# A graph kernel on one core: counting four tiles in one product, zero rows in the edge stage's products, and score tables with two buffers

## The diff under test

Three parts are put together. In `sort_edges`, one product takes the one-hots of four tiles, 128 columns by 128; the four wanted counts are the diagonal blocks of its result, which is copied once and folded by four products with pieces of an identity. In `edges_and_ranks`, the tiles `hot_line`, `base`, `parts` and the bias operands get 128 rows, those beyond the used ones set to zero once, and the products read all 128 rows. (Had 48, 25 and 3 rows.) In `score_tables`, the scaled rows and the table get two buffers, the rows of the next group are prepared ahead of the copies of this one, and ScalarE copies two of the four heads. Some semaphores are shared between stages.

```diff
@@ -146,7 +145,10 @@
         before = sb("before", [P, P], BF16)
         notbefore = sb("notbefore", [P, P], BF16)
         ones_row = sb("ones_row", [1, P], F32)
-        hist = ps("hist", [his, los])
+        hist = ps("hist", [FOUR * his, FOUR * los])
+        falls_ps = ps("falls_ps", [P, 1 + los])
+        hist_four = sb("hist_four", [FOUR * his, FOUR * los], F32)
+        ident = sb("ident", [P, P], F32)
         hist_sb = sb("hist_sb", [his, los], F32)
         line = {l.name: sb(l.name + "_line", [1, 8, l.bins], F32) for l in LISTS}
         line_i = {l.name: sb(l.name + "_linei", [1, l.bins], I32) for l in LISTS}
@@ -260,13 +266,15 @@
                 count_onehots(1, 1)
                 with dve.Fori(2, 15, 2) as i:
                     for k in range(2):
-                        dve.wait_ge(hot_used, (i + k - 1) * HG)
+                        dve.wait_ge(hot_used, i + k - 1)
                         count_onehots(i + k, k)
-                dve.wait_ge(hot_used, TILES)
-                dve.tensor_copy(hist_sb[:], hist[:]).then_inc(hist_done, 1)
-
                 dve.wait_ge(falls_done, 1)
-                dve.tensor_scalar(unsorted[:], falls_ps[0:1, :], 1.0, None, ALU.min).then_inc(flag_ready, 1)
+                dve.tensor_scalar(unsorted[:], falls_ps[0:1, 0:1], 1.0, None, ALU.min).then_inc(flag_ready, 1)
+                dve.wait_ge(hot_used, TILES // HG)
+                dve.tensor_copy(hist_four[:], hist[:]).then_inc(hist_copied, 1)
+                dve.wait_ge(hist_folded, 1)
+                dve.tensor_copy(hist_sb[:], falls_ps[0:his, 1:]).then_inc(hist_done, 1)
+
 
 
                 dve.wait_ge(line_in, 32)
@@ -391,21 +399,15 @@
             @block.tensor
             def _(pe):
 
-                def count_tile(k, t, first=False):
-                    return pe.matmul(hist[:], hot_hi[k][:, bass.ds(t, 1), :].squeeze(1), hot_lo[k][:, bass.ds(t, 1), :].squeeze(1), start=first, stop=False, skip_group_check=True)
-
                 def count_group(i, k, first=False):
                     pe.wait_ge(hot_ready, i * 4 + 4)
-                    for t in range(HU):
-                        ins = count_tile(k, t, first and t == 0)
-                    ins.then_inc(hot_used, HU)
-                    with pe.Fori(HU, HG - HU + 1, HU) as t:
-                        for j in range(HU):
-                            ins = count_tile(k, t + j)
-                        ins.then_inc(hot_used, HU)
+                    for t in range(0, HG, FOUR):
+                        ins = pe.matmul(hist[:], hot_hi[k][:, t:t + FOUR, :].rearrange("p t h -> p (t h)"), hot_lo[k][:, t:t + FOUR, :].rearrange("p t l -> p (t l)"),
+                                        start=first and t == 0, stop=False, skip_group_check=True)
+                    ins.then_inc(hot_used, 1)
 
                 pe.wait_ge(falls_ready, 1)
-                pe.matmul(falls_ps[:], ones[:], falls[:], start=True, stop=True).then_inc(falls_done, 1)
+                pe.matmul(falls_ps[:, 0:1], ones[:], falls[:], start=True, stop=True).then_inc(falls_done, 1)
                 count_group(0, 0, True)
                 count_group(1, 1)
                 with pe.Fori(2, 15, 2) as i:
@@ -413,6 +415,12 @@
                     count_group(i + 1, 1)
 
                 pe.wait_ge(consts, CONSTS)
+                pe.wait_ge(flag_ready, 1)
+                pe.wait_ge(hist_copied, 1)
+                for t in range(FOUR):
+                    ins = pe.matmul(falls_ps[0:his, 1:], ident[:, t * his:(t + 1) * his], hist_four[:, t * los:(t + 1) * los], start=(t == 0), stop=(t == FOUR - 1))
+                ins.then_inc(hist_folded, 1)
+
                 pe.wait_ge(line_ready, LINE_STEPS)
                 for l in LISTS:
@@ -513,9 +520,9 @@
     sb("sage2", [2 * D, D], stack=by_dst)
     sb("We", [P, P], stack=by_dst)
     sb("Wm", [P, P], stack=by_dst)
-    sb("We_bias", [BIAS_ROWS, J * D], BF16, stack=by_dst)
-    sb("Wm_bias", [BIAS_ROWS, J * D], BF16, stack=by_dst)
-    sb("ones_bias", [BIAS_ROWS, P], BF16, stack=by_dst)
+    sb("We_bias", [P, J * D], BF16, stack=by_dst)
+    sb("Wm_bias", [P, J * D], BF16, stack=by_dst)
+    sb("ones_bias", [P, P], BF16, stack=by_dst)
     sb("eps", [P, 1], stack=by_dst)
     sb("acc", [P, BY_DST.buckets, D + 1], stack=by_dst)
     sb("src_index", [P, TILES + RING // 2], I32, stack=by_dst)
@@ -870,14 +881,14 @@
         made_ready = sem("made_ready")
         stored = [sem(f"stored{k}") for k in range(2)]
         started = s["gather_started"]
-        s["gathers_begun"] = STARTED = s.get("gathers_begun", 0) + 1
+        s["gathers_begun"] = STARTED = s.get("gathers_begun", 0) + 9
 
         line = pair("line", [HL, J * P], BF16)
-        hot_line = [sb(f"hot_line{k}", [HL, J, P], F16) for k in range(4)]
+        hot_line = [sb(f"hot_line{k}", [P, J, P], F16) for k in range(4)]
         hot_hi = [sb(f"hot_hi{k}", [P, J, HI], BF16) for k in range(4)]
         hot_lo = [sb(f"hot_lo{k}", [P, J, LO], BF16) for k in range(4)]
-        base = pair("base", [HI, J + 1, LO])
-        parts = pair("parts", [HI, J + 1, 2, LO], F16)
+        base = pair("base", [P, J + 1, LO])
+        parts = pair("parts", [P, J + 1, 2, LO], F16)
         same = sb("same", [P, 4, P])
         before_in_tile = pair("before_in_tile", [P, J])
         chosen = sb("chosen", [P, J, 2, LO])
@@ -971,7 +982,7 @@
 
                 def count(v, r, turn):
                     before = s["src_start"][:] if known(v) and v == 0 else base[1 - r % 2][:, J, :]
-                    pe.matmul(base_ps, s["ident"][0:HI, 0:HI], before.unsqueeze(1).broadcast_to([HI, J + 1, LO]), start=True, stop=False, skip_group_check=True)
+                    pe.matmul(base_ps, s["ident"][:, 0:HI], before.unsqueeze(1).broadcast_to([P, J + 1, LO]), start=True, stop=False, skip_group_check=True)
                     for t in range(J):
                         ins = pe.matmul(base_ps[:, t + 1:, :], hot_hi[r % 4][:, t, :], hot_lo[r % 4][:, t, :].unsqueeze(1).broadcast_to([P, J - t, LO]),
                                         start=False, stop=(t == J - 1), skip_group_check=True)
@@ -992,7 +1003,7 @@
                     if not (known(v) and v == 0):
                         pe.wait_ge(place_step, (v - 1) * PLACE_STEPS + 1)
                     for t in range(J):
-                        ins = pe.matmul(found_ps[:, t], hot_line[r % 4][0:HI, t, :], parts[r % 2][:, t], start=True, stop=True)
+                        ins = pe.matmul(found_ps[:, t], hot_line[r % 4][:, t, :], parts[r % 2][:, t], start=True, stop=True)
                     ins.then_inc(found_ready, 1)
 
                 def flip(v, r, turn):
@@ -1037,6 +1048,8 @@
 
             @block.vector
             def _(dve):
+                for padded in hot_line + base + parts:
+                    dve.memset(padded[:], 0.0).then_inc(started, 1)
                 dve.memset(s["acc"][:], 0.0).then_inc(started, 1)
                 dve.wait_ge(started, STARTED)
 
@@ -1049,7 +1062,7 @@
                     dve.tensor_tensor(hot_lo[r % 4][:], s["src_lo"][:, cols].unsqueeze(2).broadcast_to([P, J, LO]),
                                       s["iota_b"][:, 0:LO].unsqueeze(1).broadcast_to([P, J, LO]), ALU.is_equal)
                     dve.wait_ge(line_loaded[r % 2], turn * (TURN * 16) + (r // 2 + 1) * 32)
-                    dve.tensor_scalar(hot_line[r % 4][:].rearrange("h j p -> h (j p)"), line[r % 2][:], s["line_ids"][0:HL, :], None, ALU.is_equal).then_inc(hots_ready, 1)
+                    dve.tensor_scalar(hot_line[r % 4][0:HL].rearrange("h j p -> h (j p)"), line[r % 2][:], s["line_ids"][0:HL, :], None, ALU.is_equal).then_inc(hots_ready, 1)
 
                 def places(v, r, turn):
                     c = Count(place_step, v * PLACE_STEPS)
@@ -1078,7 +1091,7 @@
 
                 def split(v, r, turn):
                     dve.wait_ge(rounded, v + 1)
-                    dve.scalar_tensor_tensor(parts[r % 2][:, :, 1, :], base[r % 2][:], UNIT, parts[r % 2][:, :, 0, :], ALU.mult, ALU.subtract).then_inc(parts_ready, 1)
+                    dve.scalar_tensor_tensor(parts[r % 2][0:HI, :, 1, :], base[r % 2][0:HI], UNIT, parts[r % 2][0:HI, :, 0, :], ALU.mult, ALU.subtract).then_inc(parts_ready, 1)
 
                 def compare(v, r, turn):
                     wait(dve, summed, v - 1)
@@ -1117,9 +1130,9 @@
             def _(act):
                 def copy_base(v, r, turn):
                     act.wait_ge(base_ready, v + 1)
-                    act.activation(base[r % 2][:], base_ps, ACT.Copy)
+                    act.activation(base[r % 2][0:HI], base_ps, ACT.Copy)
                     wait(act, found_ready, v - 1)
-                    act.activation(parts[r % 2][:, :, 0, :], base_ps, ACT.Copy, scale=UNIT).then_inc(rounded, 1)
+                    act.activation(parts[r % 2][0:HI, :, 0, :], base_ps, ACT.Copy, scale=UNIT).then_inc(rounded, 1)
 
                 def copy(v, r, turn):
                     act.wait_ge(flip_ready, v + 1)
@@ -1696,69 +1712,95 @@
```

(107 more changed lines are left out.)

## The program it belongs to

```python
def L0(x, edge_index, edge_attr, ...):            # edge features summed over dst, then an MLP
    agg = segment_sum(edge_attr, dst, N)
    h = relu(relu(concat([x, agg]) @ W0 + b0) @ W1 + b1) @ W2 + b2
    return layer_norm(h, ln_g, ln_b) + x
def L1(x, edge_index, ...):                       # twice: mean of h[src] over dst, two products
    ...
def L2(x, edge_index, edge_attr, ...):            # messages with edge features
    ea = silu(edge_attr @ We + be)
    msg = silu(maximum(x[src] + ea, 0.0) @ Wm + bm)
    out = segment_sum(msg, dst, N) + (1.0 + eps) * x
    ...                                           # graph norm, + identity, relu
def L3(x, node_sign_influence, src, tgt, ...):    # attention with 4 heads, grouped by src
    scores = einsum('ehd,ehd->eh', Q[src], K[tgt]) / sqrt_d * node_sign_influence[src][:, None]
    ...                                           # softmax over the edges of one src
    out = segment_sum(V[tgt] * attn[:, :, None], src, N)
    return out.reshape(N, H * D) @ Wo + bo
```

## Baseline

| | us |
|---|---|
| time, median of 3 | 13383.0 (13378.33 to 13402.91) |
| the profiled execution's own time | 13434.66 |
| its span | 13432.6 |
| TensorE busy (share) | 8026.2 (60%) |
| VectorE busy | 5838.6 (43%) |
| ScalarE busy | 1981.8 (15%) |
| GpSimd busy | 8850.7 (66%) |

### Its profile

How to read it: one execution, slowest core, us unless ns; L and a number is a source line. 1 busy time by engine, 2 the same in 40 slices (tenths; PEclk the granted TensorE clock), 3 DMA queues, 4 the chain that set the end, 5 groups by cost and what they waited for, 6 DMA issues and landing times. The chain is left out here.

```text
span 13432.6 us, 182915 instructions
## 1 busy us (share of the span) xinstructions
PE 8026.2 (60%) x42379; PEld 7014.6 (52%) x42380; DVE 5838.6 (43%) x20704; ACT 1981.8 (15%) x5191; POOL 8850.7 (66%) x9107
## 2 busy tenths in 40 slices
PE   4388888886333333533333366666665677777768
PEld 3276666664333333433333355555553577777767
DVE  3365655566222222322222253333335455555544
ACT  0011111111000000000000011111110244444443
POOL 0077777772777777477777737777770477777761
PEclk9955555556555555555555555555555677777778
DMA  0222222220111111111111112222221222222243
GB/s 8 31 57 55 56 55 55 56 56 17 26 26 26 26 26 26 25 26 26 26 26 26 26 38 50 50 50 50 50 48 33 56 53 53 52 52 52 53 46 25
DMA packets 832526, 534.85 MB, mean 40 GB/s; under 512 B 512698, under 2 KB 654312, under 8 KB 830827
## 3 DMA queue, kind: packets, MB, share of 16 engines
q0 software_dynamic: 279040, 233.47, 11.4%
q1 hardware_dynamic: 552954, 295.63, 8.3%
HBM read 439.75 MB, written 88.35 MB: 39 GB/s over the span
## 5 line engine op out<-in xcount | busy, mean ns | idle before, releaser
L1926 POOL DMA_INDIRECT att_got<-rows,att_idx x2064 | 1963.2, 951 | 595.8 <-issue 542.8
L936 POOL DMA_INDIRECT src_table<-l_row_window,l_at x1664 | 1894.5, 1139 | 548.5 <-issue 467.2
L1257 POOL DMA_INDIRECT l_got<-rows,l_window x1664 | 1673.8, 1006 | 503.8 <-issue 503.0
L1257 POOL DMA_INDIRECT l1a_ring<-rows,l1a_window x1664 | 1617.6, 972 | 503.9 <-issue 502.1
L1257 POOL DMA_INDIRECT l1b_ring<-rows,l1b_window x1664 | 1616.9, 972 | 503.8 <-issue 502.4
L1303 PE MATMUL l1a_total<-l1a_ring,l1a_onehot 128*128 x3520 | 807.4, 421 | 1389.8 <-DMA l1a_ring<-rows,l1a_window 1386.1
L1303 PE MATMUL l1b_total<-l1b_ring,l1b_onehot 128*128 x3520 | 807.4, 421 | 1379.5 <-DMA l1b_ring<-rows,l1b_window 1375.7
L1303 PEld LDWEIGHTS l1a_total<-l1a_ring,l1a_onehot 128*128 128x128 f32 x3520 | 767.2, 330 | 1430.0 <-issue 1430.0
L1303 PEld LDWEIGHTS l1b_total<-l1b_ring,l1b_onehot 128*128 128x128 f32 x3520 | 767.2, 330 | 1419.7 <-issue 1419.7
L1957 PE MATMUL att_flipped<-ident,att_got 128*97 128x128 f32 x2064 | 442.5, 351 | 693.1 <-DMA att_got<-rows,att_idx 604.6
L1332 DVE TENSOR_TENSOR l1a_onehot<-dst_local,iota_row 128x1024 f32<-128x1024 f32 x220 | 269.5, 1225 | 1310.4 <-PE l1a_total L1303 1309.8
(11 more groups left out here) (380 smaller groups left out, 14321.9 us busy)
## 6 DMA issues: line engine op xcount, KB each, us to landing
att_Tt<-T SPq DMA_DIRECT2D x2064, 32.5 KB
ea<-l_made SPq DMA_DIRECT2D x208, 256.0 KB
l_attr<-ea SPq DMA_DIRECT2D x208, 256.0 KB
l_ring<-in_edge_attr_dram SPq DMA_DIRECT2D x207, 256.0 KB
att_got<-rows,att_idx POOLq DMA_INDIRECT x2064
src_table<-l_row_window,l_at POOLq DMA_INDIRECT x1664
l1a_ring<-rows,l1a_window POOLq DMA_INDIRECT x1664, 2.5
l1b_ring<-rows,l1b_window POOLq DMA_INDIRECT x1664, 2.5
```

Source lines behind the costliest of these rows:

```text
L936: pool.indirect_dma_start(src_table, bass.IndirectOffsetOnAxis(ap=at[r % 2][:, t:t + 1], axis=0), row_window[r // HALF][:, r % HALF * J + ...
L1257: pool.indirect_dma_start(to(r)[:, t, 0:D], None, rows, bass.IndirectOffsetOnAxis(ap=at, axis=0)).then_inc(arrived[r % GB], 16)
L1926: pool.indirect_dma_start(got[k][:, t, 0:D], None, rows, bass.IndirectOffsetOnAxis(ap=idx[k][:, t:t + 1], axis=0)).then_inc(gathered[k], 16)
```

## A guess before measuring

Stage times add: TensorE bounds the counting, GpSimd's scatters the edge stage, waits slow the score tables. -203 - 30 + 5 = -228 us, with clock hope -240 us, gives 13,143 us, between 13,060 and 13,195 us.

## Timing with the edit

Change in run time: -1.7%.

| | before | after |
|---|---|---|
| time, median of 4 | 13391.49 us (13378.33 to 13402.91) | 13170.35 us (13162.88 to 13178.44) |
| the profiled execution's own span | 13432.6 us | 13172.7 us |
| TensorE busy | 8026.2 us (60%) | 7272.1 us (55%) |
| VectorE busy | 5838.6 us | 5796.6 us |
| GpSimd busy | 8850.7 us | 8836.2 us |

The ratio is 0.9829 with a 95% interval of 0.9817 to 0.9841: 213 to 245 us faster. The two profiled executions differ by 260 us, more than that, since the profiled one of before took 13434.66 us, above all the timed ones of the first row.

What follows compares the result with a forecast made beforehand.

Steps and rivals of the forecast that it cites:

- 324.1 us: Counting of the lists: old time of TensorE's 1664 products, 241.8 us busy plus 82.3 us of gaps.
- the 7.6 us ahead of the stage: Counting: VectorE's one-hots for one group, 7.6 us, added to 324.1 us for an old length of 331.7 us.
- hope for a better clock in two stages: Edge stage and score tables: a higher TensorE clock, taking the summed saving from 228 to 240 us.
- The zeroing: Edge stage: setting the buffers to zero adds about 5 us.
- some 14 us a group: Score tables: a group's time without waits for VectorE, from 16 us; 30 us saved, nearer 100 at full clock.
- The way to end slower: Edge stage: VectorE's shifted order makes 1664 scatters a fifth longer, adding 380 us, to 13,525 us; slower at all: chance 0.02.

## Afterwards

### Why the prediction was right, and where its terms were off

The main cause of the gain is the counting of the lists, where TensorE's products held up VectorE and no longer do: 104 narrow ones a group, most of them in a loop and 0.20 us apart, became 26 wide ones without a loop, 0.11 us apart. With the counting's part of the change alone, the kernel was 1.42% faster (interval 1.25 to 1.58%, some 190 us of 13,400), of 1.71% for all three parts. The score tables alone gave 0.47% (0.31 to 0.64%), the zero rows alone nothing (ratio 1.0007, 0.9998 to 1.0017). The three add up to some 1.8%, which fits the measured 1.59 to 1.83%. The forecast was 13,143 us, 240 us less than the 13,383 us it started from; measured were 13,170 us, 213 to 245 us less by the interval. That the total came so close is in part luck: the counting was put 10 us too high, the score tables 26 us too low, and 12 us were added for a better clock with no row behind them. By the profiled executions the stages add up to 260 us, by the medians the gain is 221 us.

**The counting: the right engine, 10 us too high, and the cost of a product laid to its size.** The forecast said that TensorE's 1664 small products set the pace before and VectorE's one-hots would after, for 203 us saved. The end of the counting came 192.8 us earlier, VectorE's idle time of 163.6 us ahead of its one-hots went to zero, and TensorE took 2.96 us for the 26 products of a group, in which it has 7.2 us. The term mis-sized was the old length of the stage, 324.1 us by adding busy and idle time of the products: first to last product takes 303.4 us in the trace. The rest is the wait for the very first one-hots (109.9 to 130.4 us), which I counted again as the 7.6 us ahead of the stage. VectorE's part was somewhat shorter than set as well, 111.1 us from first product to copy where the sum had 118 us, since its instructions overlap.

What the forecast didn't ask is why a small product cost 0.18 us. In each group of before, eight products stood ahead of a loop with fixed tiles, and 96 in a loop that picked the tile by its variable. A turn of eight took 1.25 us and 0.31 us more until the next, 0.20 us a product; the eight ahead of the loop, of the same 32 columns, added 0.21 us, 0.03 us apiece. In the trace each product of the loop but a turn's first has a register operation of 0.064 us just ahead of it, and each turn ends in a branch of 0.2 us; the written-out products of after have neither. By these rows the time went into the loop and the tile's address, and not into the product's size. If 104 narrow products in a row started as close as the eight do, which no run shows, they would by estimate take some 3 us a group, as the 26 wide ones do (2.96 us), and well under VectorE's 7.2 us. The change did both, writing out the loop and putting four tiles in one product. No run wrote out the loop alone, so their shares aren't measured and stay open; the first could have given the whole 193 us.

**The edge stage: right, and for the stated reason.** The forecast said that a faster TensorE wouldn't help since GpSimd issues scatters without a pause. The granted clock went from 0.50 to 0.65, TensorE's busy time from 420 to 360 us in 500 us, and the scatters, from first to last, took 2426 us in place of 2424 us. With half of the scatters left out, the stage took 2055 us without the zero rows and 1766 us with them, at a granted clock of 0.51 and 0.80: the zero rows gained 289 us once the scatters no longer bound the stage. What misled at first sight is that a gap of 0.3 us ahead of one scatter in eight is put down to VectorE. It is the same 0.3 us that all the others have, no wait; when GpSimd really waited, with half the scatters, it stood 3.9 us a group. With four buffers in place of two for the places that the scatters read, eight scatters still took 11.6 us, so the loop over their landing isn't the bound either. Why one scatter in each group takes 2.5 us and not 0.96 us stays open. By an estimate from these durations, its 1.5 us in 208 groups are some 300 us of this stage, more than the whole change gained. The "hope for a better clock in two stages", worth 12 us in the sum, named no price for either stage: in the edge stage it brought nothing, at the score tables 28 us. The zeroing, put at 5 us, took 2.5 us.

**The score tables: the mechanism right, the size half of it.** The forecast left the clock as it was and counted 30 us for the waits. It was 56 us in the full kernel and 59 us with the tables alone. Some 24 us of it is the pause for VectorE's scaled rows, 13 times 1.86 us, which is gone. Another 28 us is the clock: TensorE's busy time fell from 184.5 to 156.7 us for the same products, as the granted clock went from 0.60 over the stage to 0.70 and 0.80 in its middle and later stretches. So the step that missed was "some 14 us a group": with the pauses gone, the clock rose too, and a group in the fastest stretch takes 8.9 us. The Trainium skill ("TensorE: Matmul & The Clock Gate", section "What's actually happening") says that the clock is set by how busy the engine was shortly before. In this stage the trace agrees: before, TensorE was busy 38 to 42 us of each 50 us that the stage filled, at 0.53 to 0.67; with the tables' part alone it was busy 45.6 us of the first 50 us at 0.56, and then 44 to 45 us of 50 at 0.82 to 0.84. In the edge stage busy time alone doesn't explain it: there the clock rose with zero rows while busy time fell. Which of the three things (two buffers, rows prepared ahead, copies shared with ScalarE) did how much wasn't tried.

**The way to end slower,** scatters a fifth longer by VectorE's new order, did not come: their mean was 1140 ns, before 1139 ns.

### What to carry to other kernels

Before widening or speeding up an engine's work, look in that stage for an engine that has no gap longer than its own issue time; an engine busy for 84% of a stage, as TensorE here, may still not bound it. When small products are put together, the gain ends where the maker of their operands begins: its busy time per group is the floor, and first-to-last times are the safer measure of the old length than busy plus idle. Before making products larger, look at how far apart they start inside a loop and outside one: here 0.20 us and 0.03 us, so writing out the loop may be enough. A stage whose pauses go may gain as much again by the clock.

### What the runs showed of the hardware

The granted clock depends on more than how long TensorE is busy. In the edge stage TensorE was busy 420 of 500 us at 0.50, and with unused rows filled with zeros it was busy 354 to 360 us at 0.65. In the gathering with messages the only product that changed is the one for the bias, which reads 128 rows in place of 3, and the clock of that stage went from 0.51 to 0.61. Its lines by groups, 8000 to 9500 us, before and after:

```profile
L1285 PE MATMUL l_product<-Wm_bias,ones_bias 3*128 3x512 bf16 x143 | 86.2, 603 | 0.0
```

```profile
L1298 PE MATMUL l_product<-Wm_bias,ones_bias 128*128 128x512 bf16 x144 | 91.2, 633 | 0.0
```

```profile
8500.00:9500.00 1000.00, 655.29 (x2768) 565.00 (x2767) 335.07 (x950) 113.46 (x191) 769.48 (x775) 0.51 0.22 50
```

```profile
8500.00:9500.00 1000.00, 546.16 (x2762) 516.85 (x2763) 337.27 (x954) 113.88 (x191) 769.14 (x776) 0.61 0.20 50
```

The product with 128 rows takes about as long as that with 3 (633 and 603 ns). The stage itself is no faster, as GpSimd's gathers set its pace: busy 769 of 1000 us in both, 2182.4 and 2176.8 us from first to last. With all the zero rows alone, the counting and the tables as before, the clock of this stretch was 0.60; with the counting's part alone 0.51, with the tables' part alone 0.52. No run filled the bias rows alone, so in that stage the clock is tied to them by there being no other change in it.

In the counting, products of 128 by 32 started 0.03 us apart where their tiles were fixed, in rows of eight at a granted clock of 1.00, and 0.20 us apart, turns of the loop included, where the loop's variable picked the tile. Over all 1664 that is 303 us, 0.18 us apiece. 26 written-out products of 128 by 128 took 2.96 us, 0.11 us apiece.

A scatter of 128 rows issued from GpSimd took 0.96 us and 0.30 us until the next, with one of 2.3 to 2.5 us in each group of eight and one of 2.10 us in each group of four.
